# Recommendation model on one core: one 256-column Gram matmul with the two products added by the transposes, and streamed weights kept split in device memory

**Profile.** One profiled execution on the slowest core, in us unless ns is written; L12 is line 12 of the kernel. 1 busy time (PEld: TensorE's weight loads), 2 busy tenths in 40 slices (PEclk: granted clock), 3 DMA queues, 4 the chain that ended last, 5 costly groups with the idle time before them and its releaser, 6 DMA issues.

```text
span 676.0 us, 13425 instructions
## 1 busy us (share of the span) xinstructions
PE 635.6 (94%) x5200; PEld 607.8 (90%) x5200; DVE 453.8 (67%) x1012; ACT 348.6 (52%) x664; POOL 439.2 (65%) x425
## 2 busy tenths in 40 slices
PE   2879779989999999999999999999999999999997
PEld 1558569979999999999999999999999999998987
DVE  5885366565857677676857686767767685757563
ACT  3554354455545555555646464555555564645342
POOL 6777777777777777777777767776777767200000
PEclk9989789999999999999999999999999999999999
DMA  4452313365425633464336533553346432532251
GB/s 135 121 159 55 83 48 112 112 176 146 111 85 169 180 102 113 118 200 141 109 82 199 147 106 81 171 176 102 112 116 202 142 102 83 171 100 67 86 161 32
DMA packets 28977, 82.97 MB, mean 123 GB/s; under 512 B 8659, under 2 KB 8915, under 8 KB 28915
## 3 DMA queue, kind: packets, MB, share of 16 engines
q1 hardware_dynamic: 15604, 54.84, 26.7%
q0 software_dynamic: 13312, 27.29, 14.8%
HBM read 82.08 MB, written 0.01 MB: 121 GB/s over the span
## 4 chain that ended last, share of the span: by engine, by line
PE 77%; POOL 9%; DVE 5%; issue 3%; DMA 2%; ACT 2%; ACTq 0%; POOLq 0%
PE mp L661 19%; PE mp L663 17%; PE mp L662 17%; POOL G L378 9%; PE gp L766 8%; PE gp L765 7%; PE tp L748 6%; PE tp L776 2%; DVE Z L607 2%; DMA G<-tables,idx_all 1%; DVE B L544 1%; DMA raw<-wstream 1%; ACT R L526 1%; ACT staged L463 1%; PE tp L787 1%
## 5 line engine op out<-in xcount | busy, mean ns | idle before, releaser
L378 POOL DMA_INDIRECT G<-tables,idx_all x416 | 436.7, 1050 | 139.8 <-issue 123.4
L463 ACT ACTIVATE staged<-mp,biases 128x256 f32<-128x256 f32 (+1 forms) x200 | 99.2, 499 | 190.0 <-PE mp L663 186.7
L661 PE MATMUL mp<-A,Wring 128*128 128x256 f32 (+1 forms) x544 | 164.5, 302 | 2.6 <-ACT staged L463 2.3
L663 PE MATMUL mp<-A,Wring 128*128 128x256 f32 (+1 forms) x544 | 157.3, 289 | 0.0
L662 PE MATMUL mp<-A,Wring 128*128 128x256 f32 (+1 forms) x544 | 157.1, 289 | 0.0
L544 DVE TENSOR_TENSOR Wring<-raw,Wring 128x1024 fp32r<-128x1024 f32 (+2 forms) x99 | 119.3, 1212 | 45.6 <-ACT Wring L481 39.1
L766 PE MATMUL gp<-E 128*123 128x112 f32 x512 | 113.9, 272 | 0.0
L765 PE MATMUL gp<-E 128*123 128x112 f32 x512 | 110.5, 265 | 0.8 <-DVE E L547 0.8
L661 PEld LDWEIGHTS mp<-A,Wring 128*128 128x128 f32 x544 | 103.6, 190 | 5.4 <-ACT staged L463 3.0
L662 PEld LDWEIGHTS mp<-A,Wring 128*128 128x128 f32 x544 | 103.8, 191 | 1.4
L663 PEld LDWEIGHTS mp<-A,Wring 128*128 128x128 f32 x544 | 103.2, 190 | 1.8
(11 more groups left out here) (60 smaller groups left out, 1008.2 us busy)
## 6 DMA issues: line engine op xcount, KB each, us to landing
raw<-wstream SPq DMA_DIRECT2D x96, 512.0 KB, 3.6
G<-tables,idx_all POOLq DMA_INDIRECT x416, 2.7
raw<-wt SPq DMA_DIRECT2D x5, 512.0 KB, 4.0
raw<-xt SPq DMA_DIRECT2D x2, 384.0 KB, 3.3
raw<-bw SPq DMA_DIRECT2D x1, 512.0 KB, 3.7
idx_all<-idx SPq DMA_DIRECT2D x1, 208.0 KB, 2.6
raw<-bw SPq DMA_DIRECT2D x1, 192.0 KB, 2.6
raw<-bw SPq DMA_DIRECT2D x1, 128.0 KB
```

What stands on the lines that cost most here:

```text
L378: pool.indirect_dma_start(G[:, t * D:(t + 1) * D], None, tables, bass.IndirectOffsetOnAxis(idx_all[:, U * TABLES + t:U * TABLES + t + 1], ...
L463: act.activation(staged[:, (ns - 1) % 2, 0:w], mp[:, mp_bank(st), 0:w], ACT.Relu, bias=biases[:, col:col + 1]).then_inc(block_emptied, 1)
L661: pe.matmul(o, whi, xhi, start=(k == 0), stop=False)
L663: last = pe.matmul(o, wlo, xhi, start=False, stop=(k == last_k))
```

**Starting point.**

| | before |
|---|---|
| median of 3 executions | 678.38 us (678.3 to 680.64) |
| profiled execution, own time | 677.76 us |
| its span | 676.0 us |
| mean granted TensorE clock | 0.987 of full speed |
| busy: PE / DVE / ACT / POOL | 635.6 / 453.8 / 348.6 / 439.2 us |
| indirect gathers (L378) | 416, mean 1050 ns each, idle before them 139.8 us in all, most of it "issue" |
| split of one streamed block | ACT 1053 ns (L481, x96), DVE 1212 ns (L544, mean of its group) |
| copy of Gram products to `X` on ACT (L517) | x128, mean 341 ns |
| load of one 512 KB weight block | median 3.6 us from issue to landing |
| moved by DMA | 82.97 MB, mean 123 GB/s |

**Computes.**

```python
def _dlrm_forward(numerical_input, categorical_inputs, emb_tables, bot_params, top_params):
    x = numerical_input                       # (2048, 13)
    for w, b in bot_params:                   # 13 -> 512 -> 256 -> 128
        x = jax.nn.relu(x @ w.T + b)
    bottom = x
    emb = jax.vmap(lambda tbl, idx: tbl[idx])(emb_tables, categorical_inputs.T)   # 26 tables of 12500 x 128
    concat = jnp.concatenate([bottom[:, None, :], jnp.transpose(emb, (1, 0, 2))], axis=1)
    inter = jnp.einsum('bnd,bmd->bnm', concat, concat)
    ti, tj = jnp.tril_indices(NUM_TABLES + 1, -1)
    inter_flat = inter[:, ti, tj]             # 351 pairs
    pad = jnp.zeros((numerical_input.shape[0], 1), dtype=bottom.dtype)
    y = jnp.concatenate([bottom, inter_flat, pad], axis=1)
    for w, b in top_params[:-1]:              # 480 -> 1024 -> 1024 -> 512 -> 256
        y = jax.nn.relu(y @ w.T + b)
    w, b = top_params[-1]                     # 256 -> 1
    return y @ w.T + b
```

**Change tried.**

- Gram product: where a matmul of the high parts by the high parts and one of the high by the low parts were accumulated (112 columns each), one matmul now has both as its 256 moving columns, and leaves the two products side by side. `X` keeps both, and the "fwd" step adds them by two accumulating transposes instead of one. A Gram step holds 4 matrices in place of 8, so there are twice as many Gram steps, each with the same size of copies.
- Weights: the 12 streamed blocks are split once, in segment 0, and both parts are stored to device memory (1 MB each block). Segments 1 to 7 load both parts straight into a ring of four slots; the two new slots lie in the second half of `A`, which only the bottom network uses. Four splits, not two, stand at the end of the head.
- The scratch of the index arithmetic moves from `X` to `R`.

```diff
 BOTTOM = TABLES
-GROUPS = 8
+GROUPS = 4
 GRAMS = P // (S * GROUPS)
...
     steps += front + fwd_steps(0, 0, FWDS) + [("x0", 0)] + back_steps(0, 0, 2) + ahead_steps(1) + back_steps(0, 2, 3)
-    return steps + [("split", 0, 0), ("split", 0, 1)]
+    return steps + [("split", 0, k) for k in range(SLOTS)]
...
     if n == SEGS:
-        return with_splits(halves(b), seg, None)
+        return halves(b)
     steps = weave(b[:18], front_steps(n), LEAD)
...
     steps += ahead_steps(n + 1) + b[22:] + back_steps(n, 2, 3)
-    return with_splits(steps, seg, n)
+    return with_splits(steps) if seg == 0 else steps
...
-def with_splits(steps, seg, nxt):
+def with_splits(steps):
...
         if st[0] == "block" and L1 <= st[2] < L3:
-            k = st[2] - L1 + 2
+            k = st[2] - L1 + SLOTS
             if k < STREAM:
-                due = [("split", seg, k)]
-    return out + ([("split", nxt, 0), ("split", nxt, 1)] if nxt else [])
+                due = [("split", 0, k)]
+    return out
...
-def raw_number(seg, k):
-    return RAW_HEAD + STREAM * seg + k + 1
-
-
-def dlrm(nc, idx, xt, bw0, bw1, bw2, bias, w4, b4, wt0, wt3, wstream, tables, y):
+def raw_number(k):
+    return RAW_HEAD + k + 1
+
+
+def slot_used(seg, k):
+
+    if seg == 0 and k < SLOTS:
+        return NB
+    return BLK_AT["block", seg, L1 + k - SLOTS] if k >= SLOTS else BLK_AT["block", seg - 1, L3 + k - SLOTS]
+
+
+def dlrm(nc, idx, xt, bw0, bw1, bw2, bias, w4, b4, wt0, wt3, wstream, tables, w_split, y):
     with ExitStack() as ctx:
...
-        A = sb("A", [P, 16, TILE], F32R)
+        A = sb("A", [P, 32, TILE // 2], F32R)
         B = sb("B", [P, 16, TILE // 2], F32R)
...
         E = sb("E", [P, 2, P, ITEM_PITCH], F32R)
-        X = sb("X", [P, P, ITEMS], F32)
+        X = sb("X", [P, SEG_UNITS[0] * P // S, 2, ITEMS], F32)
         R = sb("R", [P, ITEMS, S, ITEMS], F32)
...
         tp = ctx.enter_context(nc.psum_tensor("tp", [P, 2, 512], F32))
-        gp = ctx.enter_context(nc.psum_tensor("gp", [P, 2, GROUPS, GRAM_N], F32))
+        gp = ctx.enter_context(nc.psum_tensor("gp", [P, 2, GROUPS, 2, GRAM_N], F32))
         mp = ctx.enter_context(nc.psum_tensor("mp", [P, 2, 512], F32))
+        Awide = A[:].rearrange("p (a c) n -> p a (c n)", c=2)
+        rest = A[:, 16:32].rearrange("p (i a) n -> p i (a n)", i=4)
+        ring = [Wring[:, 0], Wring[:, 1], rest[:, 0:2], rest[:, 2:4]]
         Bwide = B[:].rearrange("p (a c) n -> p a (c n)", c=2)
...
             for k in range(2):
-                sp.wait_ge(w_lo, raw_number(0, k) - 2)
+                sp.wait_ge(w_lo, raw_number(k) - 2)
                 sp.dma_start(raw[:, k, :], wstream[k]).then_inc(raw_landed[k], 16)
-            def reload(seg, k):
-                sp.wait_ge(w_lo, seg * STREAM + raw_number(0, k))
-                sp.dma_start(raw[:, k % 2, :], wstream[(k + 2) % STREAM]).then_inc(raw_landed[k % 2], 16)
-
-            with sp.Fori(0, SEGS - 1) as seg:
+            def slot(k):
+
+                return ring[k % SLOTS].rearrange("p h c -> p (h c)").bitcast(F32)
+
+            for k in range(STREAM):
+                sp.wait_ge(w_lo, raw_number(k))
+                if k + 2 < STREAM:
+                    sp.dma_start(raw[:, k % 2, :], wstream[k + 2]).then_inc(raw_landed[k % 2], 16)
+                sp.dma_start(w_split[k], slot(k)).then_inc(w_saved[k % SLOTS], 16)
+            for i in range(SLOTS):
+                sp.wait_ge(w_saved[i], 16 * (STREAM // SLOTS))
+            for seg in range(1, SEGS):
                 for k in range(STREAM):
-                    reload(seg, k)
-            for k in range(STREAM - 2):
-                reload(SEGS - 1, k)
+                    sp.wait_ge(block_done, slot_used(seg, k))
+                    sp.dma_start(slot(k), w_split[k]).then_inc(w_landed[k % SLOTS], 16)
             sp.wait_ge(block_emptied, len(BLK_AT))
...
             q = P // S * (U - FIRST_UNIT[unit_segment(U)]) + GROUPS * h
-            at_s = slice(s * GRAM_W, s * GRAM_W + ITEMS)
-            return X[32 * s:32 * s + rows, q:q + GROUPS, :], gp[32 * s:32 * s + rows, h % 2, :, at_s]
+            at_s = slice(s * ITEM_PITCH, s * ITEM_PITCH + ITEMS)
+            return X[32 * s:32 * s + rows, q:q + GROUPS], gp[32 * s:32 * s + rows, h % 2, :, :, at_s]
...
             if b < 4:
-                return A[:, 8 * (t % 2) + b], A[:, 8 * (t % 2) + 4 + b], b
+                return Awide[:, 8 * (t % 2) + b], Awide[:, 8 * (t % 2) + 4 + b], b
             return Bwide[:, 4 * (t % 2) + b - 4], Bwide[:, 4 * (t % 2) + b - 2], b
...
-        def slot_used(seg, k):
-
-            if seg == 0 and k < 2:
-                return NB
-            return BLK_AT["block", seg, L1 + k - 2] if k >= 2 else BLK_AT["block", seg - 1, L3 + k - 2]
-
...
                 elif kind == "split":
-                    seg, k = a
-                    act.wait_ge(raw_landed[k % 2], 16 * ((raw_number(seg, k) - 1) // 2 + 1))
-                    act.wait_ge(block_done, slot_used(seg, k))
-                    act.activation(Wring[:, k % 2, 0], raw[:, k % 2], ACT.Copy).then_inc(w_hi, 1)
+                    _, k = a
+                    act.wait_ge(raw_landed[k % 2], 16 * ((raw_number(k) - 1) // 2 + 1))
+                    act.wait_ge(block_done, slot_used(0, k))
+                    if k >= SLOTS:
+                        act.wait_ge(w_saved[k % SLOTS], 16 * (k // SLOTS))
+                    act.activation(ring[k % SLOTS][:, 0], raw[:, k % 2], ACT.Copy).then_inc(w_hi, 1)
                 elif kind == "bottom":
...
                 elif kind == "split":
-                    seg, k = a
-                    dve.wait_ge(w_hi, raw_number(seg, k))
-                    minus_hi(Wring[:, k % 2, 1], raw[:, k % 2], Wring[:, k % 2, 0]).then_inc(w_lo, 1)
+                    _, k = a
+                    dve.wait_ge(w_hi, raw_number(k))
+                    minus_hi(ring[k % SLOTS][:, 1], raw[:, k % 2], ring[k % SLOTS][:, 0]).then_inc(w_lo, 1)
                 elif kind == "bottom":
...
             n_idx = UNITS * TABLES
-            scratch = X[:].rearrange("p a b -> p (a b)")
+            scratch = R[:].rearrange("p n s m -> p (n s m)")
             offs, lanes = (scratch[:, c:c + n_idx].bitcast(I32) for c in (0, 1536))
...
                             pe.wait_ge(block_emptied, BLK_AT[blk] - 2)
-                            pe.wait_ge(w_lo, raw_number(seg, q))
+                            if seg == 0:
+                                pe.wait_ge(w_lo, raw_number(q))
+                            else:
+                                pe.wait_ge(w_landed[q % SLOTS], 16 * ((seg - 1) * (STREAM // SLOTS) + q // SLOTS + 1))
                         src, first = (A, L0) if b < L2 else (B, L1)
                         start = b in (L1, L2)
-                        products(blk, [(Wring[:, q % 2, 0, k * P:(k + 1) * P], Wring[:, q % 2, 1, k * P:(k + 1) * P],
+                        products(blk, [(ring[q % SLOTS][:, 0, k * P:(k + 1) * P], ring[q % SLOTS][:, 1, k * P:(k + 1) * P],
                                         src[:, k, 0:w], src[:, 8 + k, 0:w], ready(first, k) if start else None)
...
                         p = S * (GROUPS * h + i)
-                        out = gp[0:GRAM_M, h % 2, i, 0:S * GRAM_W].rearrange("p (s m) -> p s m", s=S)
                         half = E[:, 0, p:p + S, :].rearrange("d s m -> d (s m)")[:, 0:GRAM_M]
-                        pe.matmul(out, half, E[:, 0, p:p + S, 0:GRAM_W], start=True, stop=False)
-                        last = pe.matmul(out, half, E[:, 1, p:p + S, 0:GRAM_W], start=False, stop=True)
+                        both = E[:, :, p:p + S, :].rearrange("d h s m -> d h (s m)")
+                        last = pe.matmul(gp[0:GRAM_M, h % 2, i], half, both, start=True, stop=True)
                     last.then_inc(gp_done, 1)
...
     y = nc.dram_tensor("y", (1, BATCH), mb.dt.from_np(np.dtype("float32")), kind="ExternalOutput").ap()
+    w_split = nc.dram_tensor("w_split", (STREAM, P, 2 * RAWC), mb.dt.from_np(np.dtype("float32")), kind="Internal").ap()
     dlrm(nc, t["idx"], t["xt"], t["bw0"], t["bw1"], t["bw2"], t["bias"], t["w4"], t["b4"], t["wt0"], t["wt3"],
-         t["wstream"], t["tables"], y)
+         t["wstream"], t["tables"], w_split, y)
     r = run_bass_kernel_spmd(nc, [arrays], core_ids=[0])
```

More of the change, by code:

```diff
@@ L58 @@
 GRAM_N = S * ITEM_PITCH
-GRAM_W = ITEMS + 1
 CHUNK = 4
@@ L80 @@
 STREAM = 12
+SLOTS = 4
 RAW_HEAD = 10
@@ L301, in dlrm @@
         w4_hi = sem("w4_hi")
+        w_saved = [sem(f"w_saved{i}") for i in range(SLOTS)]
+        w_landed = [sem(f"w_landed{i}") for i in range(SLOTS)]
         tp_done, tp_act, tp_dve = sem("tp_done"), sem("tp_act"), sem("tp_dve")
@@ L356, in _ @@
         def _(pool):
-            offs, lanes = (X[:].rearrange("p a b -> p (a b)").bitcast(I32)[:, c:c + UNITS * TABLES] for c in (0, 1536))
+            offs, lanes = (R[:].rearrange("p n s m -> p (n s m)").bitcast(I32)[:, c:c + UNITS * TABLES] for c in (0, 1536))
```

(7 more changed lines are left out.)

**Outcome.** Change in run time: -2.4%.

The changed kernel takes 662.87 us (median of 4 executions, 662.83 to 663.62), the kernel before 678.63 us (4 executions); the ratio is 0.9764, with a 95% interval of 0.9744 to 0.9785. The profiled execution has a span of 661.1 us, against 676.0. An execution can be some per cent slower at a lower granted clock: two of the ten with the weight part alone were (692.08 and 693.58 us, at 0.96), and its ratio is taken from the other eight, whose median is 683.64 us. The ratios in the experiments are to executions of the kernel before that were taken beside them: a median of 679.47 us for the first four, 678.63 us for the last two.

The account below looks back on a forecast made before the run. The prediction took TensorE to bound the steady segments, with GpSimd close behind. From 678.4 us it took 21 for the Gram part and added 6 (4 for splits, 2 for gather waits): 663 us, range 650 to 677.

Parts of the forecast that it names:

- TensorE sets the steady segments: Steady segments: TensorE busy 72.97 of 73.36 us, so taking weight splits from ScalarE and VectorE is worth little by itself.
- The size of the Gram term: Steady segments: 64 pairs save 6.3 us, 27 more transposes cost 2.8; net 3.5 us a segment, 21 us over six.
- Nothing gained in segment 0: Segment 0 and the head: paced by gathers, so no gain was counted there.
- The four splits give back 4 us: Head's end: two more loads and splits, with segment 0's evictions queued behind them, cost an estimated 4 us.
- loads that land in 3.6 us: Head's end: the two more loads for the four splits were taken to land in 3.6 us.
- 2 us of late gathers: Segments with streamed weights: gathers land later and GpSimd is near its limit, so 2 us of waits were added.
- the 300 that the prediction had taken: Weight traffic: 12.6 MB a segment at some 300 GB/s when active, 42 us of 70, which fits with four slots.
- GpSimd is close behind: Steady segments: 52 gathers at 1.33 us need 69.4 us, just below the forecast segment of about 69.9 us.
- The way to a slower kernel that I named: Weight streaming: gathers cost 0.1 us more each, 52 take 75 us a segment, about 688 us; chance of slower 0.11.

Follow-up runs that it names:

- the first four: Gram part alone on the kernel before, 663.05 us; on the changed kernel: Gram part taken back, 684.35; third and fourth split later, 661.66; 224-column Gram matmul, 660.23.
- the last two: On the changed kernel: eleven of twelve split-weight stores left out, 658.65 us; segments 1 to 7 loading only the high parts, 661.82 us.

**Why the prediction was right, and where its steps were off.**

The prediction was 663 us, faster, and 662.87 was measured (ratio 0.9764, 0.9744 to 0.9785). The main cause is the Gram part: where 64 pairs of 112-column matmuls a segment became 64 matmuls of 256 columns, a TensorE-bound segment fell from 73.37 to 70.03 us. With that part alone the kernel took 663.05 us, ratio 0.9751 (0.9731 to 0.977); with the weight part alone it took 684.35 us, ratio 1.0061 (1.0031 to 1.0092). So the weight part brought nothing that these times show.

**TensorE sets the steady segments: right.** It was busy for 72.97 of 73.36 us before and for 69.96 of 70.04 after. Taking the splits from VectorE and ScalarE gave a steady segment nothing: with the weight part alone VectorE's busy time fell from 453.8 to 355.4 us, and a segment took 73.68 us.

**The size of the Gram term: right, slightly too large.** I took a pair from 0.215 to 0.117 us and 27 more transposes at 0.105 us, 3.5 us a segment and 21 us in six. Measured were 0.117 to 0.12 us a Gram matmul and 0.105 us a transpose, 3.34 us in each undisturbed segment, 20.0 us in six. Why the pair was dear is shown by the run with 224 columns: it cost 0.1075 us a matmul, just what one of 112 columns had cost, so the second short matmul was paid in full for columns that ride almost free in a longer one. What sets that floor wasn't tried. The Trainium skill's page TensorE: Matmul & The Clock Gate, section Back-to-back issue gap, says that the spacing in a stream of weight loads and matmuls is set by both; its section LDWEIGHTS (loading the stationary operand) gives columns over 1.2 for the load in ns, by which 123 stationary columns would be an estimated 102.5 ns. The measured 107.5 ns at 112 and at 224 moving columns agree with a floor near that. The transposes of "fwd" don't: with 64 stationary columns, for which the same division gives an estimated 53 ns, they started every 0.105 us.

**Nothing gained in segment 0: right for the Gram part by itself.** With the Gram part alone segment 0 took 77.47 us, against 77.22 before, and TensorE's waits for gathers in it rose from 4.0 to 6.8 us: what TensorE saved, it waited. Beside the weight part this doesn't hold: segment 0 took 86.15 us with the weight part alone and 81.57 us with both.

**The four splits give back 4 us: the net was right by luck, its parts were wrong.** The 4 us were an estimate without a sum. Segment 0 grew by 4.35 us, but by 8.9 us with the weight part alone. I had reckoned with loads that land in 3.6 us. In truth the 1 MB stores, which the prediction left out of segment 0, go out between them, and a load on the chain took 7.2 us; ScalarE stood in line for it, and TensorE waited 8.0 us for the eviction behind it. Part of that was covered, since the gathers went on meanwhile: TensorE's waits for gathers in segment 0 were 2.8 us in place of 6.8 with the Gram part alone. The chain of the changed kernel, ScalarE and TensorE in that stretch, and four links further on:

```profile
103.35 7.20 DMA raw<-wstream
...
110.57 1.06 ACT L495 ACTIVATE A<-raw 128x1024 fp32r<-128x1024 f32 x1 [4.41 <-DMA raw<-wstream]
...
112.05 0.58 PE L675 MATMUL mp<-B,W 128*128 128x256 f32 x1 [7.96 <-ACT staged L475]
...
142.25 6.23 DMA G<-tables,idx_all
...
216.10 7.46 DMA G<-tables,idx_all
...
287.43 6.82 DMA G<-tables,idx_all
...
568.23 6.57 DMA G<-tables,idx_all
```

The first line is the load between the stores, the next two who stood behind it; the last four are gathers, one in segment 0 and one each in segments 1, 2 and 6. On the chain of the kernel before, in its segment 0, two gathers landed sooner:

```profile
111.52 2.82 DMA G<-tables,idx_all
...
142.99 3.95 DMA G<-tables,idx_all
```

Two runs bound the parts: with eleven of the twelve stores left out, segment 0 took 79.55 us and the kernel 658.65 us (ratio 0.9718, 0.969 to 0.9746); with the third and fourth split moved behind blocks 3 and 6, the 8.0 us wait was gone, but gathers landed late under loads and stores, TensorE's clock fell, and segment 0 took 82.55 us. Of the 4.1 us that segment 0 took above the 77.47 us of the Gram part alone, the stores thus make about 2.0; the rest stays with four splits in line. These are differences of single traces, and two traces of the same segment 0 differed by 1.3 us, so the halves are rough. Moving the two splits alone shifted the wait to the gathers.

**2 us of late gathers: right in size.** Segments 1, 2 and 6 of the changed kernel took 71.32, 70.69 and 70.47 us, 2.4 us above the others in all. In each of the three the chain that ended last runs through GpSimd's gathers and ends in one that landed late (7.46, 6.82 and 6.57 us), and in the other three it stays on TensorE. Why these three stays open: the excess was absent with half the load traffic, but also in two kernels with full loads that differed in segment 0 alone, and the Gram part alone, with the old loads of 512 KB, had 1.4 us of it in two segments behind gathers of 5.45 and 5.25 us. The queue of the weight loads and stores moved 111.46 MB in 46.5% of 661.1 us, an estimated 363 GB/s when active, more than the 300 that the prediction had taken.

**GpSimd is close behind: right without the weight part, and less so with it.** At 1.33 us a gather it would have needed 69.4 of 70.0 us. With the Gram part alone it did: in a segment of 70.07 us it had 53 gathers of 53.8 us in all, with 0.30 us before each, 69.7 us. In the changed kernel the same sum is 65.7 us (52 gathers, 50.1 us). Part of that pace was made by the very splits that the change removes. POOL and VectorE in the kernel before (start us, us):

```profile
198.56 0.94 POOL L378 DMA_INDIRECT G<-tables,idx_all  x1 [0.30 <-issue]
199.81 1.83 POOL L378 DMA_INDIRECT G<-tables,idx_all  x1 [0.30 <-issue]
...
199.59 1.23 DVE L544 TENSOR_TENSOR Wring<-raw,Wring 128x1024 fp32r<-128x1024 f32 x1 [1.03 <-ACT Wring L481]
```

A gather beside a split took 1.83 us where its neighbour took 0.94. In the kernel before, between 170 and 560 us, 94 gathers found beside a split took 1.18 us on average and the other 193 took 0.99; in the changed kernel, which has no splits there, the mean was 0.97 and none took over 1.17. The mean of all fell from 1050 ns to 989 with the weight part alone and only to 1032 with the Gram part alone. The Trainium skill's page GPSIMD Engine Reference, section Key points, says that GpSimd contends with VectorE's instructions that have two inputs in the on-chip memory, which this split has; the trace agrees. GpSimd's room is therefore what the weight part does buy, but where TensorE sets the segment it went unused, as waits for TensorE (27.4 us in all). The way to a slower kernel that I named, gathers held back to 75 us a segment, didn't come: late gathers made three segments longer, by 1.3 us at most.

**Missed: the tail, the stretch behind the last of the "fwd" marks.** The last segment has no Gram work between its blocks, and before, the two-slot ring fell behind there: the chain of the kernel before holds a load of 5.22 us at its end.

```profile
651.52 5.22 DMA raw<-wstream
```

With the weight part this link is gone from the chain, and with the weight part alone the tail fell from 68.4 to 65.3 us; with the Gram part beside it, whose 27 added transposes run in the tail too, it was 67.8 us, 2.5 us of it lost again. The prediction had put both of these terms at nothing. Added up over the profiled executions, the steady segments gave 17.7 us where the prediction had 19 (21 less the 2 of late gathers), segment 0 cost 4.4 where it had 4, and the tail and the head gave 0.6 and 0.9 us that it hadn't; the head's 0.9 is no more than heads of the same program differ. That the total came within 0.2 us is thus partly misses that cancel.

**What to carry to other kernels.**

Where TensorE is the limit, read the distance between starts, not durations: two short matmuls with the same stationary operand may cost nearly twice what one with both moving operands side by side does (0.215 us against 0.12 here), and the sum can be moved to a later accumulating step. Work taken from engines that the limiting one doesn't wait for buys nothing in the steady part; look for what it changes at the ends, where the pipeline fills and drains. Before storing something once to load it often, look at where the store lands in time: a stage paced by small gathers pays for bulk traffic beside it, and here moving the work only moved the wait.

**What the runs showed of the hardware.**

- A Gram matmul with 123 stationary columns started every 0.1075 us with 112 moving columns and with 224, and every 0.117 to 0.12 us with 256.
- While the DMA share was 0.89 to 1.01, gathers on the chain of the changed kernel landed in 6.2 to 7.5 us; one in the kernel before, at a share of 0.24, landed in 2.8. The Trainium skill's page DMA: Bandwidth & Descriptors, section Queues, rings and completion order, says that each DMA engine takes turns between its queues, a whole packet at a time; the landing times agree with that.
- Waits cost TensorE twice here: around those of segment 0 its granted clock fell from the upper of its two levels (2.4 GHz) towards the lower (1.2 GHz). It was 0.81 and 0.62 of full speed in the two stretches of 9 us from 98 us on in the changed kernel, and 0.50 in one of the kernel with the third and fourth split moved later, against 1.00 once it ran full. At 99 us product matmuls of 256 columns started 0.21 us apart, where it is 0.117 at full clock. Two rows of the changed kernel:

```profile
107.00:116.00 9.00, 3.95 (x20) 3.96 (x21) 4.49 (x10) 3.44 (x7) 7.17 (x7) 0.62 1.01 392
116.00:125.00 9.00, 9.00 (x79) 8.92 (x79) 6.71 (x16) 4.99 (x13) 6.87 (x8) 1.00 0.70 263
```
